# The causal mask of the wide attention units: from a TensorE matmul to a VectorE addition

### What does this kernel compute?

```python
scores = jnp.einsum('bgjtd,bjsd->bgjts', q, k) * scale
mask = jnp.tril(jnp.ones((T, T), dtype=bool))
scores = jnp.where(mask[None, None, None], scores, -jnp.inf)
wei = jax.nn.softmax(scores, axis=-1)
out = jnp.einsum('bgjts,bjsd->bgjtd', wei, v)
```

### What does the change do?

In units of two score groups the mask matmul is left out. VectorE adds the float mask to the last 128 columns of the second group in PSUM, waits for that addition, and then takes the maximum as before. Units of one group keep the matmul.

```diff
-                    if c0 + w == width(u):
+                    if c0 + w == width(u) and ngrp(u) == 1:
                         mm = nc.tensor.matmul(S[:, s, width(u) - P - a * 1024:width(u) - a * 1024], identb[:],
                                               maskb[:], start=False, stop=True, skip_group_check=True)
...
                 w = min(1024, width(u) - a * 1024)
                 out = (nmax if a == 0 else nmax1) if wide else nm
+                if a == 1:
+                    diagonal = S[:, score_group(u, a), w - P:w]
+                    nc.vector.tensor_tensor(diagonal, diagonal, maskf[:], ALU.add).then_inc(max_part, 1)
+                    dve.wait_ge(max_part, 2 * (j * (SG[U] - U) + (SG[u + 1] - u - 1)) - 1)
                 r = nc.vector.reduce_max(out[:, k:k + 1], S[:, score_group(u, a), 0:w], AX_X, negate=True)
                 r.then_inc(max_part if a == 1 else max_ready, 1)
                 if a == 1:
-                    dve.wait_ge(max_part, j * (SG[U] - U) + (SG[u + 1] - u - 1))
+                    dve.wait_ge(max_part, 2 * (j * (SG[U] - U) + (SG[u + 1] - u - 1)))
                     nc.vector.tensor_tensor(nm[:, k:k + 1], nmax[:, k:k + 1], nmax1[:, k:k + 1], ALU.min
                                             ).then_inc(max_ready, 1)
```

More of the change, by code:

```diff
@@ L508, in sem @@
             return sems.enter_context(nc.semaphore("p2_" + name))
-        ident, identb, maskb = own.ident, own.identb, own.maskb
+        ident, maskf, identb, maskb = own.ident, own.maskf, own.identb, own.maskb
         kT = sb("kT", [P, NT, 2, 512], F32R, kb=3)
```

### What did one profiled run look like?

The page is one execution under the profiler, slowest core; times in us unless marked ns, Lnnn a source line. Parts: engine busy times, 40 slices in busy tenths (PEclk is TensorE's granted clock), DMA queues, the critical chain, the costliest instruction groups (busy, mean ns, idle before and its releaser), DMA issues. The chain is left out here.

```text
span 2162.0 us, 41335 instructions
## 1 busy us (share of the span) xinstructions
PE 2042.1 (94%) x13409; PEld 1808.2 (84%) x13409; DVE 1679.5 (78%) x3483; ACT 1369.5 (63%) x2747; POOL 851.0 (39%) x813
## 2 busy tenths in 40 slices
PE   8999989999999999999999999899959999999990
PEld 6888878998888988889888999788748999999990
DVE  5899987877678776787767877578877888888884
ACT  3677776766667666676656766332326877777773
POOL 1000013332233332333223333044455777787773
PEclk9999999999999999999999999999979999999995
DMA  7558553110531105301062000667637999999997
GB/s 241 189 209 287 217 210 111 61 64 21 158 115 41 59 21 174 111 30 59 22 225 99 29 21 21 241 242 287 235 112 218 298 299 297 296 292 293 296 250 257
DMA packets 140266, 362.62 MB, mean 168 GB/s; under 512 B 16304, under 2 KB 33328, under 8 KB 135472
## 3 DMA queue, kind: packets, MB, share of 16 engines
q1 hardware_dynamic: 111408, 292.09, 38.5%
q0 software_dynamic: 28672, 68.17, 13.2%
HBM read 224.27 MB, written 135.94 MB: 167 GB/s over the span
## 5 line engine op out<-in xcount | busy, mean ns | idle before, releaser
L654 PE MATMUL p_S<-p_kT,p_q 128*128 128x512 f32 (+3 forms) x1920 | 474.0, 377 | 14.0 <-ACT p_prob L732 12.0
L654 PEld LDWEIGHTS p_S<-p_kT,p_q 128*128 128x128 f32 x1920 | 324.2, 190 | 62.9 <-ACT p_prob L732 17.6
L843 POOL TENSOR_SCALAR p_prob<-p_prob,p_inv 128x128 f32<-128x128 f32 (+7 forms) x256 | 192.7, 753 | 452.3 <-DVE p_inv L792 452.3
L843 POOL TENSOR_SCALAR p_prob<-p_prob,p_inv,p_part 128x1024 f32<-128x1024 f32 x128 | 153.7, 1201 | 494.3 <-DVE p_inv L797 494.3
L666 PE MATMUL p_TP<-p_ident,p_prob 128*128 128x128 f32 x2176 | 303.6, 274 | 1.8 <-DVE p_pT1l L803 1.8
L781 DVE TENSOR_REDUCE p_nmax<-p_S 128x1 f32<-128x1024 f32 (+7 forms) x256 | 252.0, 984 | 22.8 <-PE p_S L654 21.8
L666 PEld LDWEIGHTS p_TP<-p_ident,p_prob 128*128 128x128 f32 x2176 | 245.5, 141 | 26.0 <-DVE p_pT1l L803 5.6
L741 ACT CAST p_pT0h<-p_TP 128x512 fp32r<-128x512 f32 (+3 forms) x320 | 155.3, 527 | 147.7 <-PE p_TP L666 146.6
L741 ACT CAST p_pT1h<-p_TP 128x512 fp32r<-128x512 f32 (+3 forms) x320 | 154.9, 526 | 145.7 <-PE p_TP L666 145.5
L1656 POOL DMA_INDIRECT sum_scratch<-p_y,p_tokT x128 | 212.9, 1663 | 55.7 <-issue 37.5
L689 PE MATMUL p_O<-p_pT1h,p_v 128*128 128x256 f32 x1088 | 225.9, 292 | 3.2 <-DVE p_pT0l L803 3.1
(11 more groups left out here) (228 smaller groups left out, 4555.8 us busy)
## 6 DMA issues: line engine op xcount, KB each, us to landing
p_w_raw<-in_gu SPq DMA_DIRECT2D x64, 768.0 KB
qk_scratch<-p_qout SPq DMA_DIRECT2D x80, 512.0 KB, 2.8
p_q<-qk_scratch SPq DMA_DIRECT2D x16, 2048.0 KB, 8.9
o_scratch<-p_oT SPq DMA_DIRECT2D x128, 256.0 KB, 2.1
p_ot<-o_scratch SPq DMA_DIRECT2D x32, 1024.0 KB, 7.4
p_w_raw<-in_gu SPq DMA_DIRECT2D x64, 256.0 KB
v_scratch<-p_vout SPq DMA_DIRECT2D x16, 512.0 KB, 3.2
p_t_raw<-in_dn SPq DMA_DIRECT2D x32, 256.0 KB
```

The costliest lines, as they stand in the source:

```text
L654: mm = nc.tensor.matmul(out, x, y, start=(n == 0), stop=(n == 2))
L843: nc.gpsimd.tensor_scalar(prob[k][:, cols], prob[k][:, cols], inv[:, k:k + 1], scale, ALU.mult, ALU.mult).then_inc(normed, 1)
```

### What were the times without the change?

| | before |
|---|---|
| time, median of 3 | 2161.45 us (2160.99 to 2162.3) |
| the profiled execution's own time / its span | 2163.78 us / 2162.0 us |
| TensorE matmul busy | 2042.1 us (94%) |
| VectorE busy | 1679.5 us (78%) |
| ScalarE busy | 1369.5 us (63%) |
| mask matmuls (L656) | 256, median 230 ns |
| row maxima of wide units (L781, written to nmax) | 256, 362.3 to 1344.1 us |

### What did the forecast say?

The prediction took TensorE to set the pace in units of more than 1024 keys. 2161.4 us, less 15 for the mask matmuls, plus 4 for delay from VectorE's additions, gave about 2150 us, range 2142 to 2160.

### Did it help?

The kernel needs nearly the same time, 0.32% less.

The changed kernel takes 2154.89 us (median of 7, 2154.02 to 2156.76) beside 2162.3 us for the kernel before in the same runs (median of 7): a ratio of 0.9968, 95% interval 0.9959 to 0.9977, or 7.4 us less.

What follows compares the result with a forecast made beforehand.

Steps and rivals of the forecast that it cites:

- The price of one mask matmul: TensorE in units of more than 1024 keys: each mask matmul costs about 0.12 us, read from starts.
- the multiplication by 128 units, "all on the path": TensorE: 128 mask matmuls removed save about 15 us, all on the path unless something else becomes the limit.
- The price of the addition: VectorE's 128 additions, 0.35 to 0.4 us each ahead of the second maximum: about 4 us come back to TensorE.
- The place: Addition tight in the 64 units with 9 to 12 blocks of keys; with 13 to 16 it fits VectorE's idle quarter.
- The way in which it costs: In the tighter units VectorE goes from 83 to about 91% busy; delay reaches TensorE through score buffer and transposes, 4 us.
- The other side, slower at 2170 us: VectorE's loop with ScalarE limits 64 tighter units: 24 us lost against 15 won; chance 0.10 of slower by over 0.2%.

### Why was the prediction right in direction and range, and too high in its gain?

The prediction was 2150 us (2142 to 2160), about 11 us less than the 2161.4 us of before; 2154.89 us was measured beside 2162.3 us, 7.4 us less. A unit is 128 query rows of one query head; one of more than 1024 keys, called wide here, has its scores in two groups, each with a maximum on VectorE and an exponential on ScalarE, and four key heads have 32 such units each.

**The price of one mask matmul held.** It was put at 0.12 us of TensorE's time, from the starts of the matmuls around it, and not at the 0.23 us of its own row. From the last score matmuls of a unit to the third of the matmuls behind them (those that weigh the values) 1.83 us passed before and 1.71 us after, and units from 1536 keys up each got 0.08 to 0.13 us shorter.

**The term that was mis-sized is the multiplication by 128 units, "all on the path": 15 us forecast, 10.6 us measured.** With the mask left out of the wide units altogether, on both engines, so that nothing is paid for it, the kernel took 2150.87 us beside 2161.5 us. In units of 1152 keys this brought nothing (17.57 and 17.55 us for four units), in those of 1280 keys 0.16 us for four. So TensorE was not the limit before at 1152 keys, and at 1280 keys only in part. In one unit of 1152 keys the last weighing matmul starts 4.09 us after the unit's first score matmul before and 4.00 us without the mask, and the next unit's scores start at 4.36 us in both: the time won became a wait. By the rows of the timeline a unit of 4.36 us comes out of another round: scores, transposes, ScalarE's casts of them, ScalarE's exponential, which frees the half of the score buffer that the next unit's scores need. That this round is the floor is read and not shown, as no run shortened a cast or the exponential; with the first maximum cut to 512 of its 1024 keys, units of 1152 keys stayed at 4.36 to 4.37 us, so it isn't the maximum. The misreading was to take a matmul column that says 20 us of 20 for proof of the limit. The same trace before has the scores of the next unit begin 0.05 us behind the end of the exponential in units of 1152 keys, 0.05 to 0.14 us in those of 1280, and 0.24 to 2.75 us in the wider ones: in the narrowest TensorE was waiting, in the wider ones the exponential had been done before TensorE came to the scores.

The Trainium skill, "Perfetto Trace Analysis", section "Identifying the Most-Contended Engine", calls the busy share of matmuls no good measure of how close a kernel is to the roofline, as they are pipelined, and judges TensorE's headroom by the share of peak FLOPs and the share of weight loads instead. The trace agrees on the matmul share: matmuls were busy 20.00 us of 20 in a stretch with units of 1280 keys, about half of whose scores began 0.05 us behind the exponential. The share of weight loads doesn't separate the cases here: they were busy 92% of that stretch and 90% of the one of wider units, which TensorE did pace.

**The price of the addition was about right: 4 us forecast, 3.2 us measured** (the gain of 10.6 us without any mask, less the 7.4 us of the change; the intervals of the two ratios overlap a little, and unit times in the traces give 3.8 us). The 4 us were a guess and not worked out, so that their size is in part luck. The addition takes 0.29 us and puts the second maximum back by 0.32 us, a little less than the 0.35 to 0.4 us estimated. The place was partly right: not the 64 units of 9 to 12 blocks of 128 keys, put at about 4.5 us each, but those of 1152, 1280 and 1408 keys, 9 to 11 blocks; at 1536 keys (12 blocks), where a unit took 5.4 us before, the changed kernel and the one without a mask take the same 21.13 us for four units.

**The way in which it costs was named too loosely.** The prediction had VectorE near full, going from 83 to 91%, and the delay returning through the score buffer and the transposes. Over the eight units of 1152 and 1280 keys of one head VectorE was busy 80% before and 83% after. With an unused addition of 0.28 us put at the end of each step, behind the last low part of a transposed block, in the kernel without a mask, the time stayed at 2150.88 us: VectorE had the time to spare. What costs is the delay ahead of the second maximum: in every second step (outputs come in pairs of units) the exponential, the cast of an output on ScalarE, the low part of that output on VectorE and the next unit's first maximum follow it one by one, and the exponential for which TensorE's next scores wait needs that maximum. In units of 1152 to 1408 keys ScalarE waited 2.4 us for first maxima before, 2.7 us without any mask and 7.2 us after the change. With the first maximum moved ahead of that low part the changed kernel took 2150.89 us, beside 2161.5 of before, all of the loss back; the same move in the kernel before gave 2162.24 us beside 2161.63, nothing.

**The other side, slower at 2170 us,** needed the whole 0.38 us exposed in 64 units. The traces show a price of 0.05 us a unit at 1152 keys, 0.13 at 1280 and 0.07 at 1408 against the kernel without any mask, and nothing above; against before, units of 1152 and 1280 keys lost 0.04 and 0.09 us.

The main cause of the measured outcome: TensorE is rid of about 0.12 us of work per unit, which counts in the units that it paces (10.6 us in all, measured without any mask), and about 3.2 us of that go back through an addition that stands ahead of a maximum.

### What carries over to other kernels?

A matmul taken away is worth its start-to-start time, and only in the units that TensorE paces. Split a stage by unit size, and measure the gap between the end of what releases TensorE and TensorE's start: here 0.05 us where it was waiting, 0.24 us or more where it came later. A unit time that recurs whatever is taken away, here 4.34 to 4.38 us in all eight kernels traced, points at a round of a buffer. When work moves to an engine with idle time, ask what is queued behind the place where it is put: 128 additions of 0.3 us cost nothing at the end of the steps and about 3 us in all ahead of a maximum. Where an operation that waits for another engine stands in the queue ahead of one whose input is there, try the other order: in the changed kernel that gave the 3 us back, in the kernel before nothing.

### What did the runs show of the hardware?

VectorE's addition of 128x128 float elements took 0.29 us with the scores read and written in PSUM, and 0.28 us between tiles in SBUF: at this size the place of the operands hardly mattered. The bf16 mask matmul of 128 columns, 0.23 us long by its row, cost TensorE 0.12 us between float matmuls, as much as a weighing matmul of 256 columns takes from start to start.
